# Attention with all logits on one row half of TensorE and all maximum items on the other

### Which function is being tuned?

```python
b, l, d = x.shape                                   # 4, 2048, 256
proj = jnp.einsum('bld,ed->ble', x, w_in)
k_, v_, q_ = (proj[..., :d], proj[..., d:2 * d], proj[..., 2 * d:])
def heads(t):
    return t.reshape(b, l, H, HD).transpose(0, 2, 1, 3)
q, k, v = (heads(q_), heads(k_), heads(v_))
bias = tisa_bias(kernel_offsets, kernel_amplitudes, kernel_sharpness, l)   # by l - m, for each head
scale = 1.0 / np.sqrt(HD).astype(np.float32)
logits = jnp.einsum('bhld,bhmd->bhlm', q, k) * scale + bias[None]
attn = jax.nn.softmax(logits, axis=-1)
out = jnp.einsum('bhlm,bhmd->bhld', attn, v)
...
x = x + ga * attention(h)
```

### Which lines change?

All logits go to rows 64 to 127 and all items to rows 0 to 63. Queries, keys, the bias window and the shift rows are loaded to the one half that uses them, so each such transfer is issued once and not twice. A value set becomes two of 64 rows, one on each half: the first is issued beside the logits of the quad's first key tile, the second after the first item of the quad, and each waits until the one before it has ended. The items are issued in two parts, those of the second item around the bias of the fourth key tile. GpSimd stores the shift of the next step before it finishes an older step.

```diff
-        half_of = lambda kt: 1 - kt // 2 % 2
+        MAX_SIDE, LOG_SIDE = 0, ROWS
...
-            Q_DMAS, SHIFT_DMAS, WIN_DMAS, K_DMAS, V_DMAS = 2, 2, 2, 2, 1
+            Q_DMAS, SHIFT_DMAS, WIN_DMAS, K_DMAS, V_DMAS = 1, 1, 1, 1, 1
...
-                    def load_rows(scr, rows, i, at, width, done):
+                    def load_rows(scr, rows, side, i, at, width, done):
                         h, b, _ = of_step(i)
-                        for r in range(2):
-                            sp.dma_start(rows[r * ROWS:r * ROWS + STACK],
-                                         scr[b, :, h * HD:(h + 1) * HD, at:at + width]).then_inc(done, 16)
+                        sp.dma_start(rows[side:side + STACK], scr[b, :, h * HD:(h + 1) * HD, at:at + width]).then_inc(done, 16)
...
-                    def max_item(i, x, p):
-
-                        r, hf, at = 1 - x % 2, x // TPC, x % TPC * P
-                        for part in range(HB):
-                            to = hf * HW + part * CH
-                            for g in range(GROUPS):
-                                last = nc.tensor.matmul(p_max[g * COLS:(g + 1) * COLS, x % 2, part * CH:(part + 1) * CH],
-                                                        q_max[r * ROWS:r * ROWS + STACK, p, at + g * COLS:at + (g + 1) * COLS],
-                                                        k_max[r * ROWS:r * ROWS + STACK, to:to + CH],
-                                                        start=True, stop=True, tile_position=(r * ROWS, g * COLS))
-                        last.then_inc(s_mx[x % 2], 1)
+                    def max_part(x, p, part):
+
+                        hf, at = x // TPC, x % TPC * P
+                        to = hf * HW + part * CH
+                        for g in range(GROUPS):
+                            last = nc.tensor.matmul(p_max[g * COLS:(g + 1) * COLS, x % 2, part * CH:(part + 1) * CH],
+                                                    q_max[MAX_SIDE:MAX_SIDE + STACK, p, at + g * COLS:at + (g + 1) * COLS],
+                                                    k_max[MAX_SIDE:MAX_SIDE + STACK, to:to + CH],
+                                                    start=True, stop=True, tile_position=(MAX_SIDE, g * COLS))
+                        if part == HB - 1:
+                            last.then_inc(s_mx[x % 2], 1)
 
                     def log_products(p, kt):
 
-                        r, rows = half_of(kt), STACK + SHIFT_ROWS
+                        rows = STACK + SHIFT_ROWS
                         for g in range(GROUPS):
                             at = kt * P + g * COLS
                             nc.tensor.matmul(p_log[g * COLS:(g + 1) * COLS, bank_of(POS_LOG[kt]), :],
-                                             k_log[r * ROWS:r * ROWS + rows, at:at + COLS],
-                                             q_log[r * ROWS:r * ROWS + rows, p, :],
-                                             start=True, stop=False, tile_position=(r * ROWS, g * COLS))
+                                             k_log[LOG_SIDE:LOG_SIDE + rows, at:at + COLS],
+                                             q_log[LOG_SIDE:LOG_SIDE + rows, p, :],
+                                             start=True, stop=False, tile_position=(LOG_SIDE, g * COLS))
 
                     def log_bias(p, kt):
 
-                        r = half_of(kt)
                         for g in range(GROUPS):
                             y = kt * P + g * COLS
                             last = nc.tensor.matmul(p_log[g * COLS:(g + 1) * COLS, bank_of(POS_LOG[kt]), :],
-                                                    pick[r * ROWS:(r + 1) * ROWS, :],
-                                                    bias_win[r * ROWS:(r + 1) * ROWS, p, y:y + CH],
-                                                    start=False, stop=True, tile_position=(r * ROWS, g * COLS))
-                        last.then_inc(s_log[r], 1)
-
-                    def values(j):
+                                                    pick[LOG_SIDE:LOG_SIDE + ROWS, :],
+                                                    bias_win[LOG_SIDE:LOG_SIDE + ROWS, p, y:y + CH],
+                                                    start=False, stop=True, tile_position=(LOG_SIDE, g * COLS))
+                        last.then_inc(s_log, 1)
+
+                    def values(r, j):
 
                         for g in range(QUAD):
                             kt = j * QUAD + g
-                            last = nc.tensor.matmul(p_acc[g * VW:(g + 1) * VW, :], v_st[:, kt, :], probs[:, kt, :],
-                                                    start=(j == 0), stop=(j == NQ - 1), tile_position=(0, g * VW))
-                        if j == NQ - 1:
-                            last.then_inc(s_pvend, 1)
+                            last = nc.tensor.matmul(p_acc[g * VW:(g + 1) * VW, :], v_st[r * ROWS:(r + 1) * ROWS, kt, :],
+                                                    probs[r * ROWS:(r + 1) * ROWS, kt, :],
+                                                    start=(j == 0 and r == 0), stop=(j == NQ - 1 and r == 1),
+                                                    tile_position=(r * ROWS, g * VW))
+                        last.then_inc(s_pvend if j == NQ - 1 and r == 1 else s_pv, 1)
...
                         past(s_win[p], 16 * (WIN_DMAS + SHIFT_DMAS) * (turn + 1))
-                        for x in range(ITEMS):
-                            j, half = x // 2, x % 2
-                            q = (j + 2) % NQ
-                            first = x * 2
-                            for kt in (first, first + 1):
-                                if p == 0 and kt % QUAD == 0:
-                                    take(s_klog[j], 16 * K_DMAS)
-                                if POS_LOG[kt] == POS_SHIFT + BANKS:
-                                    if follows:
-                                        past(s_shT, ready(i + 1))
-                                elif POS_LOG[kt] == POS_OUT + BANKS:
-                                    if drains:
-                                        past(s_oc, ready(i - LEAD))
-                                else:
-                                    take(s_bank, 1)
+                        def slot(x):
+                            if x == 0:
+                                take(s_qmax[p], 16 * Q_DMAS)
+                            if p == 0 and x % TPC == 0 and not begins:
+                                take(s_kmax[x // TPC], 16 * K_DMAS)
+                            if x == 1:
+                                past(s_row, ready(i + LEAD - 1))
+                            else:
+                                take(s_slot, 1)
+
+                        def bank(kt):
+                            if POS_LOG[kt] == POS_SHIFT + BANKS:
+                                if follows:
+                                    past(s_shT, ready(i + 1))
+                            elif POS_LOG[kt] == POS_OUT + BANKS:
+                                if drains:
+                                    past(s_oc, ready(i - LEAD))
+                            else:
+                                take(s_bank, 1)
+
+                        for j in range(NQ):
+                            first, q = j * QUAD, (j + 2) % NQ
+                            has_values = j >= 2 or not begins
+                            if p == 0:
+                                take(s_klog[j], 16 * K_DMAS)
+                            for n in range(QUAD):
+                                kt, x = first + n, 2 * j + n // 2
+                                bank(kt)
                                 log_products(p, kt)
-                                log_bias(p, kt)
-                                if kt == first and half == 0 and (j >= 2 or not begins):
-                                    if q == 0 and not begins:
+                                if n == 0 and has_values:
+                                    if q > 0:
+                                        take(s_pv, 1)
+                                    elif not begins:
                                         take(s_acc, 1)
                                     if p == (0 if q < 2 else 1):
                                         take(s_vload[q], 16 * V_DMAS)
-                                    values(q)
-                            if more:
-                                if x == 0:
-                                    take(s_qmax[p], 16 * Q_DMAS)
-                                if p == 0 and x % TPC == 0 and not begins:
-                                    take(s_kmax[x // TPC], 16 * K_DMAS)
-                                if x == 1:
-                                    past(s_row, ready(i + LEAD - 1))
-                                else:
-                                    take(s_slot, 1)
-                                max_item(i, x, p)
-                            if x == 2 * 1 + 1:
+                                    values(0, q)
```

(112 more changed lines are left out.)

### What did one profiled run look like?

How to read it: one execution, slowest core, us unless ns; L and a number is a source line. 1 busy time by engine, 2 the same in 40 slices (tenths; PEclk the granted TensorE clock), 3 DMA queues, 4 the chain that set the end, 5 groups by cost and what they waited for, 6 DMA issues and landing times. The chain is left out here.

```text
span 5100.8 us, 158030 instructions
## 1 busy us (share of the span) xinstructions
PE 4402.7 (86%) x61720; PEld 1799.5 (35%) x61720; DVE 3352.4 (66%) x5892; ACT 2760.0 (54%) x5354; POOL 1286.2 (25%) x3157
## 2 busy tenths in 40 slices
PE   2595999989899998989898989898989899588888
PEld 1362333333333333333333333333333233155555
DVE  7443665666666666656666656665656566599998
ACT  1262665666666666656666656665656566322222
POOL 0001333333333333333333333333333333200000
PEclk6697998999999999989999999998999899799999
DMA  2243323232323233333333232323232323100000
GB/s 87 91 162 95 86 77 84 70 84 75 85 75 85 75 84 80 82 76 77 82 79 87 73 84 72 86 75 79 76 83 71 82 75 76 44 13 13 12 13 14
DMA packets 580613, 372.60 MB, mean 73 GB/s; under 512 B 404577, under 2 KB 532449, under 8 KB 578017
## 3 DMA queue, kind: packets, MB, share of 16 engines
q0 software_dynamic: 289792, 200.33, 16.0%
q1 hardware_dynamic: 288114, 168.03, 11.8%
q10 hardware_dynamic: 2544, 2.76, 0.2%
HBM read 324.28 MB, written 44.64 MB: 72 GB/s over the span
## 5 line engine op out<-in xcount | busy, mean ns | idle before, releaser
L980 DVE CUSTOM_DVE_ANT_0 half_out<-p_max,sum_tab 128x1024 bf16<-128x1024 f32 x2048 | 2458.0, 1219 | 1465.0 <-PE p_max L810 1463.7
L957 ACT ACTIVATE probs<-p_log 128x512 f32<-128x512 f32 x4096 | 2262.6, 597 | 1433.8 <-PE p_log L831 1432.1
L821 PE MATMUL p_log<-q_log,k_log 50*32 50x512 f16 x16384 | 1469.6, 402 | 295.1 <-PEq L798 271.5
L831 PE MATMUL p_log<-bias_win,pick 64*32 64x512 f16 x16384 | 1464.5, 398 | 2.1 <-issue 2.1
L810 PE MATMUL p_max<-k_max,q_max 48*32 48x512 f16 x16384 | 1292.2, 394 | 58.0 <-PEq L798 55.9
L841 PE MATMUL p_acc<-probs,v_st 128*32 128x512 f32 x8192 | 1164.5, 642 | 34.0 <-PEq L798 33.9
L821 PEld LDWEIGHTS p_log<-q_log,k_log 50*32 50x32 f16 x16384 | 479.3, 92 | 1529.7 <-issue 1431.3
L810 PEld LDWEIGHTS p_max<-k_max,q_max 48*32 48x32 f16 x16384 | 464.0, 98 | 338.6 <-issue 128.0
L1022 POOL DMA_DIRECT2D bias_win<-g_scr x512 | 347.6, 681 | 578.9 <-PE p_log L831 528.8
L831 PEld LDWEIGHTS p_log<-bias_win,pick 64*32 64x32 f16 x16384 | 447.4, 94 | 68.9 <-issue 8.8
L841 PEld LDWEIGHTS p_acc<-probs,v_st 128*32 128x32 f32 x8192 | 169.5, 110 | 509.3 <-issue 509.3
(11 more groups left out here) (131 smaller groups left out, 2942.5 us busy)
## 6 DMA issues: line engine op xcount, KB each, us to landing
bias_win<-g_scr POOLq DMA_DIRECT2D x512, 316.0 KB
sum_tab<-g_sum_scr POOLq DMA_DIRECT2D x64, 496.0 KB
k_max<-k_scr SPq DMA_DIRECT2D x256, 96.0 KB
q_max<-q_scr SPq DMA_DIRECT2D x512, 48.0 KB
k_log<-k_scr SPq DMA_DIRECT2D x512, 48.0 KB
q_log<-q_scr SPq DMA_DIRECT2D x512, 48.0 KB
q_scr<-part SPq DMA_DIRECT2D x32, 384.0 KB, 2.4
k_scr<-part SPq DMA_DIRECT2D x32, 384.0 KB, 2.7
```

Of the source, the lines that this page charges most:

```text
L821: nc.tensor.matmul(p_log[g * COLS:(g + 1) * COLS, bank_of(POS_LOG[kt]), :], k_log[r * ROWS:r * ROWS + rows, at:at + COLS], q_log[r * ROWS: ...
L831: last = nc.tensor.matmul(p_log[g * COLS:(g + 1) * COLS, bank_of(POS_LOG[kt]), :], pick[r * ROWS:(r + 1) * ROWS, :], bias_win[r * ROWS:(r ...
L957: nc.scalar.activation(probs[:, kt, :], p_log[:, bank_of(POS_LOG[kt]), :], ACT.Exp).then_inc(s_bank, 1)
L980: nc.vector.tensor_tensor_reduce(out=half_out[:, x % 2, :], in0=p_max[:, x % 2, :], in1=sum_tab[:, h % 2, at:at + HW], scale=1.0, scalar=- ...
```

### How long did it take before?

| | |
|---|---|
| median of three executions | 5114.59 us |
| the profiled execution's own time | 5102.62 us |
| its span | 5100.8 us |
| mean granted TensorE clock, share of full speed | 0.924 |
| PE busy | 4402.7 us (86%), 61720 matmuls |
| DVE busy | 3352.4 us (66%) |
| ACT busy | 2760.0 us (54%) |
| POOL busy | 1286.2 us (25%) |
| DMA: software queue, hardware queue of SP | 16.0% and 11.8% of 16 engines |

### What did the forecast say?

TensorE, working in order, was taken to bound the attention. From 5115 us, 210 us were added for the placement and 385 us taken off for the loads, giving 4940 us, range 4720 to 5150.

### What happened to the run time?

The kernel now needs 7.1% less time.

The changed kernel takes 4749.82 us (median of 4, 4741.8 to 4751.8) against 5114.28 us: ratio 0.9291, 95% interval 0.9266 to 0.9316. That is 364 us less, where 175 us less was forecast. The time lies inside the stated range, near its lower end; the direction was right, the size was not.

A forecast was written before the change was run, and what follows sets the result against it.

The forecast's parts named there:

- The step of TensorE: Attention: TensorE works in order and sets the pace, 15.27 us a step, 3910 us for 256 steps.
- Cost of the placement: Each group of four key tiles takes 3.1 to 3.2 us, 0.2 us more: 0.8 us a step, 210 us in all.
- The wait of the second set: Second value set starts some 1.2 us into the group, while the logit half ran out of work at 0.9 us.
- ScalarE does not bind: Whole kernel: ScalarE and VectorE, 54% and 66% busy, do not set the pace.
- Relief from the loads: TensorE's load waits and lower clock cost 2 us a step; three quarters go: 1.5 us a step, 385 us.
- the lower clock: After a load wait a value set takes 1.93 us in place of 1.07; estimated at 0.8 us a step.
- The earlier store of the shift: Storing the shift earlier was counted with the single loads in the 385 us of relief, without its own size.
- TensorE works in order: Attention: TensorE takes its instructions in order and so sets the pace, 15.27 us a step.

### Why the prediction had the right direction and half the size

**The main cause** is the loads. The kernel before, with its compute and its order untouched and each query, key, window and shift transfer issued once instead of twice (the other row half worked on old data), took 4710.36 us in place of 5113.23, 403 us less; the whole change took 364 us. With all these transfers doubled again in the changed kernel it took 5295.71 us, 3.5% more than the kernel before. The new placement thus gives nothing by itself: it costs 39 us with single loads and 180 us with double ones, each with some 20 us of uncertainty. Its worth is that it makes the single loads possible, as each operand is then read from one half only.

**The step of TensorE.** The prediction let TensorE set the pace of the attention's 256 steps, 15.27 us each. That held: between 1500 and 3500 us TensorE is busy 96% of the time after the change (91% before), and the mean step is 13.87 us where it was 15.24, 350 us over the attention.

**Cost of the placement, the term that was mis-sized most.** The prediction added 0.2 us for each group of four key tiles, 0.8 us a step, 210 us in all, as the second value set has to wait for the first and then holds the row half of the logits. The wait is there: the set began 1.36 us into a group, where 1.2 us had been forecast. But it held the half for 0.86 us and not for the 0.99 us of the 128-row set, and the groups did not become longer in general: in a step without waits the two groups that hold no transpose took 2.94 and 2.71 us, where both had taken some 2.95 before. The group with the shift transpose became longer, from 3.47 to 3.99 us. Why just this one is not shown; the transpose uses all 128 rows and so stands behind the late second set and the logits after it. In all, a step without a wait for loads went from 13.21 to 13.61 us and one of the other, longer kind from some 13.5 to 13.82 us. That is 0.3 to 0.4 us a step, half of the forecast or less; the runs with single loads on both placements differ by 39 us in the whole kernel, in part because some steps on the old placement still wait for value loads, up to 2.5 us.

The wait of the second set also seems to have a good side that was not foreseen. With the values back in one 128-row set, on the new placement, the kernel took 4824.73 us, 80 us more: logits then come in a burst of eight sets behind the value set, exp needs some 0.5 us for each key tile against 0.44 us of TensorE, and TensorE waits 41 us in 141 steps for exp to free a bank. That a set between the second and third key tile lets ScalarE catch up is argued from this. The sentence that ScalarE does not bind was right for its share of the span and missed this.

The Trainium skill, "TensorEngine Tiling (Array Packing)", section "Gotcha 1: PSUM Pressure", says that different row tiles must not be in one PSUM bank at the same time and that software has to keep them apart. The two value sets of 64 rows add into one accumulator, and the kernel's wait does just that; no run here left the wait out.

**Relief from the loads, mis-sized less.** The prediction took 1.2 us of waits and 0.8 us for the lower clock behind them as the loss of a step, and expected three quarters of the 2 us back, 385 us. The loss was close: 15.24 us less the 13.4 us of an undisturbed step, the mean of both kinds, is 1.9 us. But nearly all came back: the changed kernel's mean step of 13.87 us is about 0.2 us above the 13.7 us of its undisturbed ones, so some 1.7 us went and not 1.5. The sequencer's waits fell from 1.2 to 0.42 us a step, and those left are short; the mean granted clock between 1500 and 3500 us rose from 0.94 to 0.99. With loads halved on the old placement it is 0.99 as well. Step by step, then, the forecast was 0.8 less 1.5 us and the measurement 0.3 to 0.4 less 1.7 us: two thirds of the error lie in the placement.

The two terms were also taken to be independent, and they are not. With the loads halved first, the relief is 403 us and the placement then costs 39 us; with the placement first, it costs 180 us, near the forecast 210, and the relief is 543 us. The prediction had 385 and 210, which is close to the relief of the one order and to the placement's cost of the other.

The clock belongs to that relief. Before, a value set took 1.93 us instead of 1.07 after TensorE had idled for 2.10 us: the granted clock was 0.50 from 2016 to 2018 us, the lower level of 1.2 GHz instead of 2.4 GHz. A mean of 0.94 and not 0.99 is 5% of a 15.27 us step, 0.8 us, close to the forecast; this is an estimate, as if TensorE had work all that time. The Trainium skill, "TensorE: Matmul & The Clock Gate", section "HAM oscillation — how this bites in real kernels", describes waits for DMA that throttle TensorE again and again, so that each wait costs more than its length. This case's traces agree: 0.94 with the long waits, 0.99 once they are gone, and 0.93 when all loads were doubled in the changed kernel.

**Which loads.** The doubled bias windows and shift rows alone brought the changed kernel to 5022.32 us and the doubled queries and keys alone to 4854.42 us: by the ratios to the kernel before on their chip 299 and 135 us more, but 543 us together. The landing times in the traces tell what each wait was for. Between 1500 and 3500 us the kernel before has 67 waits of over 0.5 us ahead of logits. 33 of them, 76 us in sum, ended 0.44 us after a landing of the window and shift rows, and 34, 67 us in sum, ended 0.29 us after a landing of a piece of the keys; these two delays are the same from wait to wait, which marks the landing that was waited for. So both kinds of load were late, about equally often. With windows and shift rows doubled alone in the changed kernel 38 of 39 such waits are for them, with queries and keys doubled alone all 30 are for the keys, and with both doubled there are 31 and 32.

So the transfers of GpSimd's queue and of SyncE's queue also slow each other. The keys of the items (SyncE's queue) landed 3.9 us after their issue in the changed kernel, and 6.7 us after it when only GpSimd's loads were doubled, though they were still issued once; doubled themselves they took 5.4 us, and 9.9 us with both doubled (medians, from the first issue to the last landing). The Trainium skill, "DMA: Bandwidth & Descriptors", section "Issuing engines are not separate DMA queues", says that DMAs of all issuing engines end on the same 16 DMA engines and interleave. The runs agree, with these landings and with the 109 us that neither doubling costs alone. The step of 22.67 us in the kernel before is such a case: its first logit started at 2039.19 us, 17.4 us after the issue of its window pair (2021.82), and the last landing of that window and its shift rows is at 2038.75 us, with the items' keys under way.

**The earlier store of the shift** was counted on the side of relief. Put back behind the finish of the older step it gave 4754.91 us, no difference, so it had no part in the gain. Whether it would have helped with doubled loads was not tried.

### What carries over to other kernels?

When engines compute with operands kept on two partition halves, count what the second copy costs in transfers: a placement that brings no compute gain can pay by letting each operand be loaded once. Mean DMA shares of 32% say little; what counts is whether a load lands within the step ahead of its use, and here each late one was paid for twice, in the wait and in the clock after it. To size such a loss, take the steps of the trace that hold no wait as the undisturbed ones, of each kind where kinds alternate, and subtract their mean from the mean of all; do not add up the two sides of a change as if they were independent; and when TensorE's program order is rearranged, look at how evenly it feeds the engine that empties its banks, not only at the sum of its work.

### What was not expected of the hardware?

- Four fp32 matmuls of 64 rows by 32 columns, one in each column group, hold their row half for 0.86 us (2004.44 to 2005.30), where the 128-row set held the array for 0.99 us (2003.85 to 2004.84 before). The half-height set is only 13% shorter, but it leaves the other half free: the first set ran beside two key tiles' logits, which kept to 0.22 us a set.
- The placement's price grows with the disturbance: 39 us with single loads, 180 us with double ones, although the undisturbed steps of each placement (13.61 and 13.21 us) are the same in both cases. A part is in the items: with double loads the new order waits 22.6 us for their keys in 125 steps, where the old one waited 5.3 us at its items in 131. Why late loads cost the new order more stays open.
- Matmuls of one row half can start ahead of matmuls of the other half that were issued before them. In the changed kernel the last item matmuls of a group are issued behind the products of its fourth key tile, and half of them even behind its bias, but all of them started before these products:

```profile
2008.32 0.40 PE L803 MATMUL p_max<-k_max,q_max 48*32 48x512 f16 x4
...
2008.53 0.40 PE L803 MATMUL p_max<-k_max,q_max 48*32 48x512 f16 x4
2008.68 0.42 PE L815 MATMUL p_log<-q_log,k_log 50*32 50x512 f16 x4
```

That TensorE works in order, as the prediction has it, thus holds within a row half and not across the two.
